# Key padding as a 49th row of the stacked q and k, instead of a bias rebuilt for each batch

## The edit

The scratch gets a 17th row per part. Its row beside the low part of q is filled with 1, its row beside the high part of k with the pad flag times -2^127, once for all batches, by four stores ahead of the first batch. The third block of each stack load brings this row along, so the stack has 49 rows and the scores' matmul adds the product of the two rows. The bias tile is made once and holds mask plus bias only.

```diff
-    ROWS = 3 * D
+    ROWS = 3 * D + 1
+    PAD_SCORE = -2.0 ** 127
-    parts = nc.dram_tensor("qk_parts", (B, 2, 4, D, HALF, S), F32, kind="Internal").ap()
+    parts = nc.dram_tensor("qk_parts", (B, 2, 4, D + 1, HALF, S), F32, kind="Internal").ap()
...
-        pad_keys = sb("pad_keys", [P, B, S], U8)
-        base_bias = sb("base_bias", [P, TT, S])
+        pad_keys = sb("pad_keys", [B, S], U8)
+        pad_rows = sb("pad_rows", [B, 2, S])
         bias = sb("bias", [P, TT, S])
+        mask_raw = sb("mask_raw", [P, TT, S])
...
             load_w2(0)
+            sp.wait_ge(pad_rows_ready, 2)
+            for t in range(2):
+                for part, rows in ((Q_LO, pad_rows[:, 0]), (K_HI, pad_rows[:, 1])):
+                    sp.dma_start(parts[:, t, part, D], rows.unsqueeze(1).to_broadcast([B, HALF, S])).then_inc(pad_saved, 16)
...
-                    sp.dma_start(parts[bass.ds(b, 1), j, part].rearrange("o d h n -> (o h) d n"),
+                    sp.dma_start(parts[bass.ds(b, 1), j, part, 0:D].rearrange("o d h n -> (o h) d n"),
...
-                        for r, sides in ((0, slice(Q_HI, K_HI + 1)), (1, slice(Q_HI, K_LO + 1, 2)), (2, slice(Q_LO, K_HI + 1, 2))):
+                        for r, n, sides in ((0, D, slice(Q_HI, K_HI + 1)), (1, D, slice(Q_HI, K_LO + 1, 2)),
+                                            (2, D + 1, slice(Q_LO, K_HI + 1, 2))):
                             row = 64 * half + r * D
-                            src = parts[bass.ds(b, 1), t, sides, :, heads].rearrange("o x d m n -> d (o x) (m n)")
-                            sp.dma_start(stack[row:row + D, t].rearrange("d s m n -> d s (m n)").bitcast(F32),
+                            src = parts[bass.ds(b, 1), t, sides, 0:n, heads].rearrange("o x d m n -> d (o x) (m n)")
+                            sp.dma_start(stack[row:row + n, t].rearrange("d s m n -> d s (m n)").bitcast(F32),
                                          src).then_inc(stack_loaded[t], 16)
...
+            sp.wait_ge(pad_saved, 16 * 4)
             load_stack(0, first=True)
...
             rstd(0)
+            pool.memset(pad_rows[:, 0], 1.0).then_inc(pad_rows_ready, 1)
+            pool.wait_ge(ld_pad, 16)
+            pool.tensor_scalar(pad_rows[:, 1], pad_keys[:], PAD_SCORE, None, ALU.mult).then_inc(pad_rows_ready, 1)
...
             act.dma_start(cnd, cond).then_inc(ld_cond, 16)
+            act.dma_start(pad_keys[:], key_padding).then_inc(ld_pad, 16)
...
-            act.dma_start(pad_keys[:], key_padding.rearrange("(o b) n -> o b n", o=1).to_broadcast([P, B, S])).then_inc(ld_cols, 16)
...
-            def make_bias(b):
-
-                wait(dve, maxed, 2 * UNITS * b)
-                pad = pad_keys[:, bass.ds(b, 1)].to_broadcast([P, TT, S])
-                dve.scalar_tensor_tensor(bias[:], pad, -FLT_MAX, base_bias[:], ALU.mult, ALU.add).then_inc(bias_ready, 1)
...
-            dve.tensor_tensor(base_bias[:], bias[:], base_bias[:], ALU.add).then_inc(base_ready, 1)
+            dve.tensor_tensor(bias[:], mask_raw[:], bias[:], ALU.add).then_inc(bias_ready, 1)
...
-            make_bias(0)
...
-                    if s == 7 and nxt:
-                        make_bias(b + 1)
                     if s == 7 and prev:
                         first_residual(b - 1)
-                    if s == 7 and nxt:
-                        dve.wait_ge(bias_ready, b + 2)
```

More of the change, by code:

```diff
@@ L152, in build_block @@
         w_rounded, w_split = sem("w_rounded"), sem("w_split")
-        base_ready, bias_ready, bq_scaled = sem("base_ready"), sem("bias_ready"), sem("bq_scaled")
+        ld_pad, pad_rows_ready, pad_saved = sem("ld_pad"), sem("pad_rows_ready"), sem("pad_saved")
+        bias_ready, bq_scaled = sem("bias_ready"), sem("bq_scaled")
         ln_stats, ln_moments, ln_var_eps, ln_rstd, xhat_ready = (sem(n) for n in (
@@ L194, in _ @@
             for t in range(TT):
-                sp.dma_start(base_bias[:, t], attn_bias[t * P:(t + 1) * P, :]).then_inc(ld_bias, 16)
-                sp.dma_start(bias[:, t], attn_mask[t * P:(t + 1) * P, :]).then_inc(ld_bias, 16)
+                sp.dma_start(bias[:, t], attn_bias[t * P:(t + 1) * P, :]).then_inc(ld_bias, 16)
+                sp.dma_start(mask_raw[:, t], attn_mask[t * P:(t + 1) * P, :]).then_inc(ld_bias, 16)
             sp.dma_start(wproj_raw, w_proj.rearrange("(t p) n -> p t n", p=P)).then_inc(ld_proj, 16)
@@ L303, in _ @@
             rstd(2)
-            pool.wait_ge(ld_cols, 16 * 4)
+            pool.wait_ge(ld_cols, 16 * 3)
             add_b_proj(0)
@@ L656, in _ @@
             split_first_q(1)
-            dve.wait_ge(ld_cols, 16 * 4)
-            dve.wait_ge(base_ready, 1)
-            make_bias(0)
+            dve.wait_ge(ld_cols, 16 * 3)
             split_first_k(1)
```

## The program it belongs to

```python
h = adaln(x, cond, Wss1, bss1)
q, k, v = split_heads(h @ Wqkv + bqkv)
scores = einsum('bhqd,bhkd->bhqk', q, k) / sqrt(16)
scores = scores + attn_mask + attn_bias
scores = where(key_padding_mask[:, None, None, :], finfo.min, scores)
x = x + merge_heads(softmax(scores) @ v) @ Wproj + bproj
x = x + gelu(adaln(x, cond, Wss2, bss2) @ Wmlp1 + bmlp1) @ Wmlp2 + bmlp2
```

## Baseline

| | |
|---|---|
| time, median of 3 runs | 601.88 us (600.53 to 604.0) |
| the profiled execution: time / span | 601.5 us / 599.7 us |
| busy in the span: TensorE / VectorE / GpSimd / ScalarE | 533.6 / 494.6 / 345.2 / 278.9 us |
| granted TensorE clock, mean, as a share of full speed | 0.98 |
| one batch in the steady stretch | 23.1 us |
| bias step: number, median duration | 16, 1.524 us |
| stack loads: number, size, median from issue to landing | 192, 128 KB, 4.7 us |

### One profiled run, no edit

The page is one execution under the profiler, slowest core; times in us unless marked ns, Lnnn a source line. Parts: engine busy times, 40 slices in busy tenths (PEclk is TensorE's granted clock), DMA queues, the critical chain, the costliest instruction groups (busy, mean ns, idle before and its releaser), DMA issues.

```text
span 599.7 us, 19022 instructions
## 1 busy us (share of the span) xinstructions
PE 533.6 (89%) x6243; PEld 462.7 (77%) x6243; DVE 494.6 (82%) x1687; ACT 278.9 (47%) x570; POOL 345.2 (58%) x334
## 2 busy tenths in 40 slices
PE   3758898998998898898988988798999999999998
PEld 3746676776776776776766766577999999999998
DVE  6858999999999999999999999975566765776564
ACT  2305645555555556545555556464342243224230
POOL 1557888888779779779788788891121112112100
PEclk9957999999999999999999999899999999999999
DMA  8677487478577586685695684600000100100011
GB/s 297 194 154 112 114 119 151 113 106 145 118 114 149 108 129 134 110 141 124 107 152 117 112 140 110 87 20 1 19 18 17 35 17 17 35 17 17 17 35 37
DMA packets 39074, 56.35 MB, mean 94 GB/s; under 512 B 4968, under 2 KB 31752, under 8 KB 39048
## 3 DMA queue, kind: packets, MB, share of 16 engines
q1 hardware_dynamic: 38096, 54.55, 46.2%
q10 hardware_dynamic: 952, 1.47, 0.7%
HBM read 35.02 MB, written 20.97 MB: 93 GB/s over the span
## 4 chain that ended last, share of the span: by engine, by line
PE 38%; DVE 35%; issue 17%; DMA 5%; SPq 3%; DVEq 2%; ACT 0%
DVE shifted L616 20%; PE attn_ps L791 5%; PE attn_ps L790 5%; PE attn_ps L792 5%; DVE qk L589 3%; DVE row_max L616 3%; PE scores_ps L790 3%; PE scores_ps L791 3%; PE scores_ps L792 3%; PE trans_ps L790 3%; PE trans_ps L792 2%; PE trans_ps L791 2%; DMA bias<-in_mask_SxS_ff_dram 2%; DMA stack<-qk_parts 2%; DVE v_ones L608 2%
## 5 line engine op out<-in xcount | busy, mean ns | idle before, releaser
L290 POOL TENSOR_TENSOR shifted<-shifted,row_max 128x512 f32<-128x512 f32 x256 | 272.1, 1088 | 67.9 <-DVE row_max L616 67.0
L386 ACT ACTIVATE probs_t<-trans_ps 128x512 f32<-128x512 f32 x256 | 139.0, 595 | 136.3 <-PE trans_ps L856 134.6
L616 DVE CUSTOM_DVE_ANT_0 shifted<-scores_ps,bias 128x256 f32<-128x256 f32 x512 | 185.5, 417 | 13.9 <-PE scores_ps L840 10.4
L840 PE MATMUL scores_ps<-stack 48*128 48x256 f32 x512 | 66.9, 337 | 30.2 <-DVE row_max L616 21.8
L856 PE MATMUL trans_ps<-ident,shifted 64*128 64x64 f32 x2048 | 88.6, 226 | 0.9 <-issue 0.7
L363 ACT ACTIVATE hT<-job_y,mod 128x256 f32<-128x256 f32 x64 | 32.6, 560 | 118.3 <-PE job_y L799 110.9
L279 POOL TENSOR_TENSOR ln_rs<-ln_ve,minus_half 128x2 f32<-128x2 f32 x32 | 22.4, 700 | 111.7 <-DVE ln_ve L500 111.6
L856 PEld LDWEIGHTS trans_ps<-ident,shifted 64*128 64x128 f32 x2048 | 81.6, 142 | 3.6 <-issue 1.7
L840 PEld LDWEIGHTS scores_ps<-stack 48*128 48x128 f32 x512 | 41.3, 192 | 51.9 <-issue 46.5
L870 PE MATMUL attn_ps<-probs_t,v_ones 128*32 128x256 f32 x1024 | 70.3, 393 | 1.2 <-ACT probs_t L386 1.2
L790 PE MATMUL attn_ps<-w_hi,gelu_hi 128*128 128x256 f32 x240 | 68.6, 286 | 0.0
(11 more groups left out here) (136 smaller groups left out, 1254.8 us busy)
## 6 DMA issues: line engine op xcount, KB each, us to landing
stack<-qk_parts SPq DMA_DIRECT2D x192, 128.0 KB, 4.7
qk_parts<-qk SPq DMA_DIRECT2D x128, 128.0 KB
tokens<-in_x_dram SPq DMA_DIRECT2D x16, 256.0 KB, 5.3
out_dram<-result SPq DMA_DIRECT2D x15, 256.0 KB, 2.2
probs_t<-in_L_cond_Wmlp_dram SPq DMA_DIRECT2D x1, 1024.0 KB, 9.2
result<-in_L_cond_Wmlp_dram SPq DMA_DIRECT2D x4, 256.0 KB, 5.4
shifted<-in_L_cond_Wqkv_dram SPq DMA_DIRECT2D x1, 768.0 KB, 6.9
shifted<-in_L_cond_Wss_dram SPq DMA_DIRECT2D x1, 512.0 KB, 4.3
```

The costliest lines, as they stand in the source:

```text
L290: pool.tensor_tensor(s, s, row_max[:, u, :].unsqueeze(2).to_broadcast([P, 2, S]), ALU.subtract).then_inc(shift_done, 1)
L386: act.activation(pair[:, :, 64 * half:64 * half + 64], trans_ps[half][:].rearrange("p j (t r) -> p (j t) r", r=64), ACT.Exp).then_inc(exp_ ...
L616: dve.tensor_tensor_reduce(out=shifted[:, u % 8, qt], in0=scores_ps[SCORE_BANKS[u]][:, qt], in1=bias[:, qt], scale=1.0, scalar=-FLT_MAX, o ...
L840: last = pe.matmul(scores_ps[SCORE_BANKS[2 * p + half]][:, qt], stack[rows, p // 4, 0, p % 4, qt * P:(qt + 1) * P], stack[rows, p // 4, 1, ...
```

## Forecast, written ahead of the run

The prediction took VectorE to set the pace while attention runs: about 1.3 us a batch back, 19 to 20 us in all, against 0 to 1 us for pad stores, giving 583 us, range 576 to 597 us.

## On the chip

The changed kernel took 803.77 us (median of 4 runs, 802.11 to 804.89), the kernel before on the same chip 602.1 us: a ratio of 1.334 (95% interval 1.330 to 1.339). It is slower by a third.

A forecast was written before the change was run, and what follows sets the result against it.

The forecast's parts named there:

- the landing time of the loads: First-half stack loads, issued within 2.73 us from 186.43 us, take 4.7 us to land, there at about 193.5 us.
- 17 partitions spread badly over the 16 DMA engines: Strongest way to slower: stack loads land some 3 us later, +30 us against -20, about 611 us; slower's chance 0.12.
- room of 1 us: In each batch, first-half stack loads land at about 193.5 us, before the scores that need them start at 194.4 us.
- VectorE sets the pace of attention in the kernel before, and the bias step is on its path: During attention VectorE is busy 109.92 of 113 us; the bias step holds it 1.52 us at each turn of a batch.
- About 1.3 of 1.52 us a batch comes back: In attention, 15 turns of a batch regain about 1.3 us each, 19 to 20 us, TensorE at 20.5 of about 21.6.
- Four pad stores cost 0 to 1 us during loading: Four small added stores of the pad row during loading, priced at 0 to 1 us in all.

## Afterwards

### Why the prediction was wrong

**The main cause.** Where q and k come back from the scratch, one load in three now has 17 partitions instead of 16, and such a load is carried by one DMA engine instead of 16. The trace of the changed kernel shows a DMA share of 0.06, 1/16, at 25 GB/s while TensorE waits, and its packet counts come out with 34 large packets and 1 small one for a load instead of 32 and 16. TensorE's scores then wait some 11.5 us for these loads in each batch of the steady stretch, and a batch takes 35.80 us instead of 23.10. With the same kernel and 16 partitions in these loads (the 49th row loaded once) the time was 588.8 us instead of 803.8; with the row brought for each batch by a separate load of one partition it was 589.8 us; with 18 partitions, which the packets show on 9 engines, 596.5 us. The 17th row's bytes, its stride in the scratch and the 49-row matmul are not the cause, since kernels that kept them were not slower than the kernel before (600.9 us beside them). The Trainium skill, page "DMA: Bandwidth & Descriptors", section "Why a DMA increments its semaphore by 16 and not by 1", states that a DMA uses the largest number of engines up to 16 that divides the size of the slowest dimension (of more than one element) of both sides; the counts read from the packets, 1 for 17 partitions and 9 for 18, agree.

**The step that failed** is the landing time of the loads. The prediction gave the loads with 17 partitions the 4.7 us that loads with 16 had taken, found them about 1 us early for the scores, and so put the 17th partition at nothing in its sum, without a reason from a row. It did name "17 partitions spread badly over the 16 DMA engines" as the strongest way to the other side, but set it at 3 us more for a load and 611 us in all: the right place, with the size far too small. In its place the runs showed one engine carrying the whole load. At the 25 GB/s that the changed trace shows for one engine, such a load takes 5.6 us, an estimate, and every half of a stack has two of them; no room of 1 us holds that. The loads of x on the same queue came late too. Together it made 215 us: 803.8 us against 588.8 with 16 partitions in these loads.

**VectorE sets the pace of attention in the kernel before, and the bias step is on its path: right.** With the bias step gone and 16 partitions in every large load, the kernel is 12 us faster than before (588.8 against 600.9 us, ratio 0.980, 0.978 to 0.982), and nearly all of it lies in the steady batches, 15 x 0.79 us. Both this time and the 589.8 us with the row brought by a load of its own lie inside the forecast range of 576 to 597 us.

**About 1.3 of 1.52 us a batch comes back: too much.** It was 0.79, with 16 partitions in the loads. VectorE's busy time fell by 1.65 us a batch (from 22.49 to 20.84), but its idle time rose by 0.86 (from 0.61 to 1.47). The waits say for whom: in each batch about 0.8 us for scores and 0.3 us for the projection, both made by TensorE. TensorE was busy for 20.5 of 23.1 us in the kernel before, and the prediction took the 1.1 us that were left to a 21.6 us batch as enough for all but 0.2 us of the gain. The trace shows more: TensorE is busy for 20.4 us of the 22.31, and two waits for VectorE make up the rest, 1.2 us before it transposes the attention output and 0.8 us until VectorE has read earlier scores out of the buffers that the next ones go to. So each of the two engines waits for the other at fixed points of the batch. That these waits keep the rest of the gain is read from the trace; which step would have to move to get it was not tried.

**Four pad stores cost 0 to 1 us during loading: in keeping with the runs.** With the 49th row in a load of its own the first scores started at 34.1 us, against 33.7 before. With 18 partitions, where the pad stores are twice as large, they started at 40.5 us, so the price does not stay small at twice the size. The changed kernel's own start, at 43 us, is late by its first 17-partition loads: its stack loads were issued from 24.1 us (23.6 with the row in a load of its own), and the scores waited 15.2 us for them (6.2).

### What to carry to other kernels

When a change adds a row to a transfer, look at the new partition count before its bytes: 16 to 17 here turned a load on 16 DMA engines into a load on one and cost 215 us, while separate loads of the one row cost nothing that the times could show. In a profile the sign is a chain held by DMA while the DMA share falls; 0.06 is one engine of 16, and here the number of packets under 512 B told how many engines a load used. And when the pacing engine is relieved, read what the next one has left at its fixed waits, not only its busy sum: about half of the 1.65 us a batch that VectorE saved came back as its own waits for TensorE.

### What was not expected of the hardware

- Wide loads that were issued behind loads on one engine, on the same queue, came late. In the changed kernel the x loads, of 128 partitions, landed after 19.1 us instead of 5.3, and the sync queue itself was held: a stack load's issue took up to 5.8 us, against 1.7 before. What exactly blocks was not tried.
- The waits cost more than their length. After a stretch without matmuls, from 211 to 221 us, the granted clock in the changed kernel stood at 0.50, TensorE's level of 1.2 GHz, and the first work ran at that: four score matmuls of a pair took 0.80 us in the chain at 221.67 us, against 0.43 to 0.51 us in the steady stretch of the kernel with 16 partitions. The rows are the windows of the changed kernel from 219 to 228 us, busy time of TensorE, its loads, VectorE, ScalarE and GpSimd, then clock, DMA share and GB/s:

```profile
219.00:221.00 2.00, 0.00 (x0) 0.00 (x0) 0.00 (x0) 0.00 (x0) 0.00 (x0) 0.50 0.14 46
221.00:223.00 2.00, 1.33 (x19) 1.36 (x20) 0.31 (x1) 0.00 (x0) 0.00 (x0) 0.50 0.35 128
223.00:226.00 3.00, 3.00 (x22) 2.75 (x19) 2.47 (x13) 1.12 (x3) 2.04 (x2) 0.62 0.06 26
226.00:228.00 2.00, 2.00 (x38) 1.35 (x37) 1.49 (x9) 1.89 (x4) 0.64 (x1) 1.00 0.07 27
```

From 226 us on the clock is back at 1.00. The lower mean clock of the changed kernel, 0.86, goes with the waits: with 16 partitions in these loads, and the same 49-row matmuls, it is 0.985.
